# Two of four tiles of LayerNorms 0, 2, 4 and 5 normalised by ScalarE instead of VectorE

## The diff under test

In LayerNorms 0, 2, 4 and 5 the last two tiles of each half are written by ACT, as `Identity(x * rstd + drop)` with `drop = -mean * rstd`; DVE makes `drop` in two operations on 128x2 values, one behind the statistics and one ahead of its own two tiles. ACT's part has its place in the list at the `norm` step, behind a wait for `drop_ready`. Whoever reads xn waits for one of two semaphores by tile. The hunks for the tile `drop` and the two semaphores are left out.

```diff
@@ -78,6 +78,7 @@
 RING = 4
 
 EARLY = {1: 3, 6: 3}
+SHARED = (0, 2, 4, 5)
 
 MORE = 11
 PARCELS = E1 + MORE
...
@@ -236,12 +237,18 @@
 
         return [s for s in order if s[0] in ("stats", "estat")].index(step) + 1
 
-    def normed_count(k, t):
+    def by_act(step):
+
+        return part(step)[2:] if step[0] == "norm" and step[1] in SHARED else part(step)[:0]
+
+    def normed_count(k, t, shared=False):
 
         n = 0
         for s in order:
             if s[0] in ("norm", "enorm"):
                 for u in part(s):
+                    if (u in by_act(s)) != shared:
+                        continue
                     n += 1
                     if (s[1], u) == (k, t):
                         return n
...
@@ -408,6 +417,13 @@
 
             steps = [s for s in order if s[0] == "norm" and s[1] in RESIDUAL_BIAS]
             eng.wait_ge(biased, steps.index(("norm", layernorm, h)) + 1)
+
+        def await_xn(eng, k, t):
+
+            if t in by_act(("norm", k, t // TPH)):
+                eng.wait_ge(xn_by_act, normed_count(k, t, True))
+            else:
+                eng.wait_ge(xn_ready, normed_count(k, t))
 
         def filled(ins, name):
 
...
@@ -663,7 +679,8 @@
 
                     pack, name = RESIDUAL_BIAS[step[1]]
                     pool.wait_ge(pack_loaded[pack], 16)
-                    pool.wait_ge(xn_ready, normed_count(step[1], TPH * h + TPH - 1))
+                    for t in tiles(h)[-3::2]:
+                        await_xn(pool, step[1], t)
                     pool.tensor_tensor(x[:, th(h), :], x[:, th(h), :], bc(piece(pack, name).unsqueeze(1), [P, TPH, D]),
                                        ALU.add).then_inc(biased, 1)
                 elif kind in ("stats", "estat"):
...
@@ -888,7 +905,7 @@
                     pe.wait_ge(pack_loaded["l0"], 16)
                     b = claim(("lnT", step[1], h))
                     for i, t in enumerate(tiles(h)):
-                        pe.wait_ge(xn_ready, normed_count(step[1], t))
+                        await_xn(pe, step[1], t)
                         last = pe.transpose(b[:, P * i:P * i + P], xn[:, t, :], ident)
                     filled(last, ("lnT", step[1], h))
                 elif kind == "qk0":
...
@@ -1131,6 +1148,10 @@
                 if kind == "fold":
                     act.wait_ge(pack_loaded["l0"], 16)
                     act.activation(identb[:], piece("l0", "ident"), ACT.Copy).then_inc(identb_set, 1)
+                elif kind == "norm" and step[1] in SHARED:
+                    act.wait_ge(drop_ready, [s for s in order if s[0] == "norm" and s[1] in SHARED].index(step) + 1)
+                    for t in by_act(step):
+                        act.activation(xn[:, t, :], x[:, t, :], ACT.Identity, scale=rstd[:, t:t + 1], bias=drop[:, t:t + 1]).then_inc(xn_by_act, 1)
                 elif kind == "turn":
                     name = ("lnT", step[1], h)
                     if step[1] == 6 and h == 1:
...
@@ -1287,10 +1308,19 @@
                 for t in part(step):
                     last = dve.bn_aggr(mv[:, t, :], stats[:, t, :])
                 last.then_inc(stats_ready, 1)
+                if step[0] == "stats" and step[1] in SHARED:
+                    dve.wait_ge(stats_ready, stats_count(step))
+                    both_ = slice(part(step)[2], part(step)[3] + 1)
+                    link(dve.tensor_scalar(drop[:, both_], mv[:, both_, 0], -1.0, None, ALU.mult))
 
             def normalise(step):
                 dve.wait_ge(rstd_ready, stats_count((("stats", "estat")[step[0] == "enorm"],) + step[1:]))
+                if len(by_act(step)):
+                    both_ = slice(by_act(step)[0], by_act(step)[1] + 1)
+                    dve.tensor_tensor(drop[:, both_], drop[:, both_], rstd[:, both_], ALU.mult).then_inc(drop_ready, 1)
                 for t in part(step):
+                    if t in by_act(step):
+                        continue
                     dve.tensor_scalar(xn[:, t, :], x[:, t, :], mv[:, t, 0:1], rstd[:, t:t + 1], ALU.subtract, ALU.mult).then_inc(xn_ready, 1)
 
             def scores(layer, t):
```

More of the change, by code:

```diff
@@ L283, in build @@
         rstd = sb("rstd", [P, TILES])
+        drop = sb("drop", [P, TILES])
         rl = sb("rl", [P, TILES, E1])
@@ L387, in build @@
         stats_ready, rstd_ready, xn_ready = sem("stats_ready"), sem("rstd_ready"), sem("xn_ready")
+        drop_ready, xn_by_act = sem("drop_ready"), sem("xn_by_act")
         squares_ready, squares_summed, roots_ready, qk_normed = (sem(n) for n in ("squares_ready", "squares_summed", "roots_ready", "qk_normed"))
```

## The program it belongs to

```python
def _layernorm(x, axis=-1, eps=1e-05):
    m = jnp.mean(x, axis=axis, keepdims=True)
    v = jnp.var(x, axis=axis, keepdims=True)
    return (x - m) / jnp.sqrt(v + eps)

x = x + _L0_attn_ref(_layernorm(x), ...)        # LayerNorm 0
x = x + _L0_xattn_ref(_layernorm(x), ctx, ...)  # 1
x = x + _L0_ffn_ref(_layernorm(x), ...)         # 2 (a further one inside it is 3)
x = x + _L1_attn_ref(_layernorm(x), ...)        # 4
x = x + _L1_xattn_ref(_layernorm(x), ctx, ...)  # 5
x = x + _L1_ffn_ref(_layernorm(x), ...)         # 6
```

## Baseline

| | |
|---|---|
| median of 3 runs (lowest to highest) | 322.27 us (321.22 to 324.31) |
| the profiled execution: time, span in the trace | 319.6 us, 317.9 us |
| mean granted clock of TensorE | 0.952 |
| busy: PE, DVE, ACT, POOL | 272.2 (86%), 190.6 (60%), 161.7 (51%), 123.1 us (39%) |
| chain that ended last: PE, DVE, issue, POOL, ACT, DMA | 53%, 19%, 8%, 8%, 6%, 4% |

### Profiler output for the unedited kernel

The page is one execution under the profiler, slowest core; times in us unless marked ns, Lnnn a source line. Parts: engine busy times, 40 slices in busy tenths (PEclk is TensorE's granted clock), DMA queues, the critical chain, the costliest instruction groups (busy, mean ns, idle before and its releaser), DMA issues.

```text
span 317.9 us, 7337 instructions
## 1 busy us (share of the span) xinstructions
PE 272.2 (86%) x2798; PEld 203.7 (64%) x2798; DVE 190.6 (60%) x612; ACT 161.7 (51%) x298; POOL 123.1 (39%) x142
## 2 busy tenths in 40 slices
PE   1987998978899988989988994867899999999870
PEld 0773577644444553658854883457899999999760
DVE  4559999977776379799656986502263332224144
ACT  1276986645535535787646753052754354642410
POOL 2760883662000333265434262274203142114670
PEclk9999999999999999999999997557999999999995
DMA  7920280000000000000000026012276457764122
GB/s 242 418 91 2 66 294 2 3 0 3 0 0 2 1 1 0 2 2 2 2 4 2 2 62 207 10 56 72 65 217 173 143 132 195 199 179 129 51 59 74
DMA packets 17266, 25.17 MB, mean 79 GB/s; under 512 B 1552, under 2 KB 10512, under 8 KB 16912
## 3 DMA queue, kind: packets, MB, share of 16 engines
q1 hardware_dynamic: 16464, 23.12, 23.4%
q0 software_dynamic: 768, 1.57, 1.7%
HBM read 21.61 MB, written 4.85 MB: 83 GB/s over the span
## 4 chain that ended last, share of the span: by engine, by line
PE 53%; DVE 19%; issue 8%; POOL 8%; ACT 6%; DMA 4%; POOLq 0%; DVEq 0%; SPq 0%; ACTq 0%
PE banks L713 47%; POOL slots_x L682 3%; DVE sc L1302 3%; POOL yg L687 3%; DVE top L1307 3%; PE banks L892 2%; PE banks L797 2%; ACT pT L1120 1%; DVE stats L1285 1%; ACT q1T L1120 1%; DMA xg<-slots_x 1%; DVE x L1319 1%; DVE x L1418 1%; DMA yg<-slots_y,slot_i 1%; DVE kexp L1474 1%
## 5 line engine op out<-in xcount | busy, mean ns | idle before, releaser
L695 POOL TENSOR_TENSOR sc<-sc,top 128x1024 f32<-128x1024 f32 x16 | 30.4, 1907 | 30.4 <-DVE top L1307 30.4
L1591 DVE SCALAR_TENSOR_TENSOR x<-banks,rl,x 128x128 f32<-128x128 f32 x64 | 18.0, 344 | 40.2 <-PE banks L713 40.2
L642 POOL TENSOR_TENSOR w1r<-ws,zero 128x256 fp32r<-128x256 f32 x16 | 9.8, 614 | 81.6 <-DMA ws<-in_experts 50.7
L1120 ACT ACTIVATE pT<-banks 128x512 f32<-128x512 f32 (+1 forms) x42 | 22.8, 583 | 23.8 <-PE banks L713 16.2
L1120 ACT ACTIVATE hid<-banks,ws 128x512 f32<-128x512 f32 x32 | 20.8, 703 | 27.2 <-PE banks L713 27.1
L713 PE MATMUL banks<-ws,hid 128*128 128x128 f32 x256 | 30.8, 275 | 1.7 <-ACT hid L1120 1.7
L713 PEld LDWEIGHTS banks<-ws,hid 128*128 128x128 f32 x256 | 30.0, 192 | 3.1 <-issue 2.6
L713 PE MATMUL banks<-xr,w1r 128*128 128x512 f32 x96 | 25.8, 407 | 0.0
L713 PE MATMUL banks<-pack_ctx 96*64 96x256 f32 (+2 forms) x116 | 23.1, 433 | 0.0
L1302 DVE SCALAR_TENSOR_TENSOR sc<-banks,masks 128x512 f32<-128x512 f32 x32 | 20.5, 681 | 0.4 <-PE banks L713 0.3
L1307 DVE TENSOR_REDUCE top<-sc 128x16 f32<-128x1024 f32 x16 | 19.5, 1220 | 1.7
(11 more groups left out here) (217 smaller groups left out, 588.3 us busy)
## 6 DMA issues: line engine op xcount, KB each, us to landing
wx<-in_experts SPq DMA_DIRECT2D x27, 257.0 KB, 3.8
ws<-in_experts SPq DMA_DIRECT2D x16, 257.0 KB, 3.0
slots_x<-in_x SPq DMA_DIRECT2D x3, 512.0 KB, 6.2
xg<-slots_x SPq DMA_DIRECT2D x6, 256.0 KB, 3.1
slots_y<-yb SPq DMA_DIRECT2D x6, 256.0 KB, 4.1
pack_ctx<-in_ctx SPq DMA_DIRECT2D x1, 1281.0 KB, 10.4
masks<-in_masks SPq DMA_DIRECT2D x1, 1024.0 KB, 7.9
pack_f<-in_f SPq DMA_DIRECT2D x1, 1006.5 KB, 12.4
```

The lines of the kernel that those rows point to most:

```text
L695: pool.tensor_tensor(s, s, bc(top[:, slot(h), :].unsqueeze(2), [P, NH, S]), ALU.subtract).then_inc(shifted, 1)
L1120: read_out(act.activation(dst, bank(name) if src is None else src, func, **kw), name)
L1591: last = dve.scalar_tensor_tensor(x[:, t, :], by_tile(bank(name))[:, i, :], rl[:, t, e:e + 1], x[:, t, :], ALU.mult, ALU.add)
```

## A guess before measuring

The prediction took PE to bound the kernel over the span, with a relay of engines where the change acts. It summed 322.3 + 1.1 + 1.0 + 0.3 = 324.7 us, with 8 chances in 10 for 321.0 to 327.5 us.

## Measured

The edit cost 1.6% of the run time.

The changed kernel takes 327.42 us (median of 4 runs, 325.03 to 328.97); the kernel before, timed with it, 321.8 us. The ratio is 1.0156 with a 95% interval of 1.0106 to 1.0207: slower by 5.0 us (3.4 to 6.7). Ratios are formed over the undisturbed executions of both kernels, and so can differ from the quotient of the two medians.

The account below looks back on a forecast made before the run.

Parts of the forecast that it names:

- LayerNorm 0, half 1: ACT reaches its two tiles only behind the four evacuations of qk0.0, so tiles and transposes delay xnT: +1.1 us.
- LayerNorm 5, half 0: ACT waits for oT.1 until 162.25 us, so the transposes must wait for ACT's tiles until about 163.65: +1.0 us.
- The other six together: Remaining shared steps, each between -0.4 us where DVE leads and +0.8 us where ACT's evacuations are held up: +0.3 us together.
- DVE's relief: DVE loses 16 tile operations (6.2 us), gains 16 small ones (3.0 us): about 3 us, useful only where DVE sets the path.
- ACT's price: ACT gets 16 tile operations of about 0.40 us each, 0.8 us per shared step.
- The other side: Strongest counter-case: attention stages' slack swallows the delays and most of DVE's 3 us relief counts: 319.5 us, no separate chance.

## Looking back

### Why the prediction was right in its main steps and short in size

**The outcome and its cause.** The change made the kernel slower by 1.6% (1.1 to 2.1%), 327.42 us against 321.8 us. The forecast was 324.7 us, +2.4 us; the measured time lies 0.1 us inside the upper end of the range of 321.0 to 327.5 us, and "slower by over 1%" had had a chance of 0.35, less than "within 1%" with 0.55. The main cause is where ACT's two tiles stand in ACT's fixed order: in four of the eight shared steps they hold up an evacuation (ACT's copy out of a PSUM bank), or wait behind one, that PE needs next. Between one copy to xnT and the next, these four stretches grew by 1.07, 0.60, 1.02 and 0.76 us, 3.45 us in all, and by 1.29, 0.60, 1.02 and 0.77 us in a second trace. In LayerNorm 2, 0.35 and 0.43 us of this are DVE's, as told below; the other 2.7 us come with ACT's tiles.

With ACT's tiles of LayerNorms 0 and 5 put ahead of the evacuations instead of behind them, the kernel that shares only these two went from +1.8 us (0.5 to 3.2) to -0.5 us (-1.5 to +0.6) against the one before; with LayerNorm 4 shared too, 12 of the 16 tiles on ACT, it was at +0.7 us (-0.3 to +1.7). For LayerNorm 2 the cause is read from the traces; no kernel was run with its ACT tiles moved. The Trainium skill, "TensorE: Matmul & The Clock Gate", section "Architectural detail: the array is 16× 32×32, not 1× 128×128", says that ACT's and DVE's queues keep strict order; by that rule a wait holds everything behind it, and the traces agree: in LayerNorm 2, half 1, a bank that was full at 79.4 us was copied only from 80.74 us on, behind ACT's wait and its two tiles.

**LayerNorm 0, half 1: +1.1 us forecast, +1.07 us measured.** Forecast as two tiles of 0.8 us and half of the four transposes behind the evacuations of qk0.0. The pair took 0.87 us and the last transpose 0.34 us; xnT began at 18.35 instead of 17.17 us. Right in mechanism and size; the second trace has 1.29 us.

**LayerNorm 5, half 0: +1.0 us forecast, +0.76 us measured.** Right in mechanism: ACT took its tiles only behind the evacuation of oT.1, and PE stood 0.77 us for them. From the start of that evacuation to xnT it was 0.69 us and became 1.77 us, 1.08 us more. The stretch shows less because it holds the attention stage ahead too, which was 0.16 to 0.31 us shorter in the four kernels in which this step itself cost nothing (LayerNorm 2 alone, LayerNorm 4 alone, and the two with ACT's tiles put ahead).

**The other six together: +0.3 us forecast, +1.4 us measured. This term failed in size.** LayerNorm 2 cost 0.60 and 1.02 us; the other four steps changed by +0.11 (LayerNorm 0, half 0), 0.03 (LayerNorm 4, half 0, where it alone was shared), -0.08 and -0.27 us. The forecast said that in only two of eight steps ACT's place is late; it had bounded a step with held evacuations at +0.8 us and did not look at which steps those were. In half 0 of LayerNorm 2 the pair went in between the evacuations k1T and pT, and pT fed the next matmuls; that cost 0.25 us. The other 0.35 us came from DVE, whose first small operation for `drop` stood ahead of the work for xs that the chain ran through (mv to xs 1.92 instead of 1.57 us); the forecast had counted these operations only against DVE's relief. In half 1 ACT reached its step before DVE's `drop` was there, waited, did two tiles, and only then copied the bank that routing needed: PE stood 0.91 us, and xnT began 0.58 us later behind DVE's first operation. The other 0.43 us are a gap ahead of `drop` whose cause is open; it was 0.07 us longer than before, not 0.43 us, with LayerNorm 2 alone shared. That kernel took 1.6 us (0.4 to 2.9) more than the one before.

**ACT's price.** Forecast 0.40 us a tile, from an activation of the same size with another scale and bias; measured 0.48 us. A pair overlaps to 0.87 us, so this was worth under 0.1 us a step. The Trainium skill, "ScalarE: Activation LUTs", section "What ACT_TABLE_LOAD costs", has 280 ns + 0.833 ns for each element of a row with the bias read by row, and some 93 ns for a further operand of that kind; for 128 elements that is an estimate of 0.48 us, and the trace's 482 ns agree.

**DVE's relief** was forecast at 3 us in all, of little worth on the path. Busy time fell by 2.4 us (190.6 to 188.2). Of little worth was right: the one gain that repeats is 0.08 us in LayerNorm 4, half 1, in all four traces of kernels that share it. The 0.27 us that LayerNorm 5, half 1, gained in one trace were a loss of 0.15 us or so in the two kernels with ACT's tiles put ahead, which relieve DVE just as much there.

**What was not in the sum: TensorE's clock.** The four steps, with the small gains elsewhere, come to 3.2 us in either trace of the changed kernel. The rest, 2.3 and 2.4 us, lies in two stretches of each, in which the same matmuls run at half clock (four of them in 2.96 instead of 1.98 us). One of these falls wanders: it is at 84 us in the first trace (+1.26 us) and not in the second (+0.02 us), which has one near 165 us instead, and a kernel identical to that before up to 119 us had one at 81 to 84 us, worth 1.03 us. The other, at 228 us, is in both traces (+1.00 and +1.08 us), but also in kernels whose steps cost nothing (+2.60 us with LayerNorm 4 alone). The Trainium skill, "TensorE: Matmul & The Clock Gate", section "What's actually happening", knows two states, half rate when the engine has been idle and full rate when it has been busy; by that rule a fall follows a stand, and at 228 us it does, behind 3.85 us, while around 81 us the same stand of 0.40 us was followed by a fall in one execution and not in another.

Some of the low clock is the change's own. In both of its traces, and in that with LayerNorms 0 and 5 alone, the clock falls to 0.50 between 19 and 24 us, behind stands of 1.1 to 1.3 and 0.69 us around the late transposes; it is 1.00 there in the five other traces. The mean granted clock was 0.931 to 0.949 in all eight executions of the changed kernel, and 0.951 or more in 25 of 43 of the kernel before (a stray one of 1,401.71 us left out). But that early fall lengthened its stretch in none of the three, and no run shows whether the change also makes the falls that cost time more frequent: nothing was run with PE kept busy through its stands. The two timings give +5.0 (3.4 to 6.7) and +3.4 us (0.0 to 6.8), where the steps come to 3.2 us. That the forecast range held the result is in part luck, as its sum had no term for the clock.

**The other side.** That the attention stages would swallow the delays (319.5 us) did not happen. The delay of LayerNorm 0 was there 43 us later, at xnT of LayerNorm 1: 1.14 us in the first trace (61.90 against 60.76 us), 0.89 us of 1.14 us in the second.

### What to carry to other kernels

Work that is moved to an idle engine is priced by its place in that engine's order, not by its length or by the engine's share of idle time: ask for each instance what the engine was doing just then, what stands behind the new wait, and who needs that next. Ask the same of each small operation that the move adds on the old engine: one of 0.17 us cost 0.35 us where it stood on the chain. Look at every instance, as the cheap ones hide the dear one: the same change cost about 0.1 us or less at four places and 0.6 to 1.1 us at four others, and nothing at two of these once ACT's tiles were moved ahead. A profiled pair with 5.4 us of difference may carry 2 us of clock falls, part of which the next execution places elsewhere; milestones between stages tell the two apart.

### What the runs showed of the hardware

- The granted clock can fall in one execution and not in another behind the same pattern of work: at 80 to 84 us it was 1.00 in the kernel before and 0.50 to 0.68 in the one with LayerNorm 4 alone shared, which was the same up to there. A fall lasted about 3 us and cost about 1 us each time in that stretch (+1.01, +1.03, +1.26 us); one of some 6 us cost 2.84 us.
- A fall need not show in the time: in three traces the clock was at half for about 3 us between 19 and 24 us, and the stretch that holds it changed by -0.04, -0.25 and -0.50 us; in a kernel without a fall there it changed by -0.50 us as well.
- Two ACT operations of 128x128 with scale and bias by row take 0.48 us each and 0.87 us as a pair; four on DVE take 1.11 us. DVE is the faster engine for this operation, and dividing four tiles by two and two hardly brings the last one earlier: from the start of `drop` to the end of ACT's pair it was 1.08 us (79.75 to 80.83).
